# Turning decoder tiles two tiles late, and normalising four tiles of x ahead of the edges

## The chip, the cores and the metric

The kernel runs on one core of one Trainium2 chip. A core has five engines that run their own instruction lists in order and meet only at semaphores: TensorE (PE in the profile; PEld is its weight load), VectorE (DVE), ScalarE (ACT), GpSimd (POOL) and SyncE (SP, which here only issues DMA transfers). The metric is the device time of one execution in microseconds (us), the median of several runs.

## The reference, cut to what matters

Four layers, each added to x (1250 nodes x 1024 features) after a layer norm; 20,000 edges:

```
y = layernorm(x);  h = sigmoid(y @ wenc.T + benc);  h2 = h @ conv
agg = segment_sum(h2[src] * edge_weight, dst)
x = x + (agg + h @ lin.T) @ wdec.T + bdec                  # graph layer 1
y = layernorm(x);  q = round(y / (absmax(y)/127));  qr = round(rhs / (absmax(rhs)/127))
x = x + (q @ qr) * scales                                   # 8 bit layer: integer product
x1 = layernorm(x) @ W1 + b1;  gnn = x1
for k in range(4): gnn = gnn + segment_sum(norm * tanh(gnn[dst]@Wi + gnn[src]@Wj + bg) * gnn[src], dst)
x = x + concat(x1, gnn)                                     # graph layer 2
x = x + sigmoid(xr @ W_r.T) * (relu(xk @ W_k.T)**2 @ W_v.T) # channel mix, xr/xk mix y with its shift
```

## The kernel before

The 1250 nodes are 10 tiles of 125 rows (`NT`, `TN`). One big SBUF area, the arena (`arena_low`, `arena_high`), holds nearly all data, so buffer names in the profile are mostly these two; PSUM has 8 banks (`bank(i)`). Every engine's order is written out by hand, and every dependence is a semaphore wait.

**Start (0 to 46 us).** SP issues the loads: source, target and weight of the edges, then ten tiles of x into five buffers (`XIN`), with the encoder weights `wenc` in four parts between them (L366 on); from the sixth tile on it waits until a buffer has been normalised. DVE first prepares the edges (16 small operations in a chain, L582 to L597), then `first_norms` normalises tiles 0 to 3 (`EARLY`): mean and variance (L553 to L557), reciprocal (L561) of the deviation that ACT's `root` gives (L1006), and the normalised tile (L571). POOL meanwhile runs a reduction across partitions over the prepared targets (L462). DVE takes its result (L618), sets up the windows in which edges are counted (L618 to L670), makes the first four pairs of one-hot tiles (L631, L633) and normalises tiles 4 to 9. PE turns each tile (8 transposes, `turn`, L1288) and ACT copies it out of PSUM (`turned_copy`, L1021). Between these ACT clears the edge matrices in 18 pieces (`zero`, L1012; `ZEROS_AT` says after which tile). After tiles 3, 5 and 7 PE runs some products of the encoder (`BESIDE`; `dense_product`, L1315), 16 in all (`SPREAD`).

**Chunks (46 to 233 us).** The edges come in 160 chunks of 125. For each PE multiplies one-hot tiles (`chunk_product`: three matmuls at L1299, one at L1301), DVE adds the result into the edge matrices (L648), and between the chunks PE works off the rest of the 184 dense products of encoder, conv and lin (L1315, L1327, L1334): `issued(c)` spreads the 168 that are left over the 160 chunks, so eight chunks are followed by two. One dense product is two PE records.

**Aggregate (233 to 320 us).** Products with the edge matrices (L1381).

**Decoder and integer stage (320 to 520 us).** For each tile t PE runs 8 decoder products (16 records, L1404) into banks 0 and 1 or 2 and 3, then turns the rounded tile before it (`turn_q(t - 1)`, L1393, bank 4). DVE adds the input (L761), normalises (L553 to L571), takes the largest magnitude and its scale (L768 to L774). ACT rounds the tile (`round_tile`, L1086, L1091: semaphore `q_rounded`), takes the next tile's root, rounds a part of the right side (`round_rhs`) and copies the turned tile out (`q_copy`, L1102). After the last decoder tile PE runs `integer_product(t)` (16 records, L1417) into banks 0 and 1, DVE scales and adds it (L791, L796) and normalises again, PE turns the result (`turn_x`), ACT copies it (`x_copy`, L1119), and PE runs `graph_input` (16 records, L1426). From the fourth tile on this is a loop. `integer_product(t)` waits until DVE has scaled the product of tile t - 1 (`int_scaled`), since both use the same banks.

**Rest (520 to 1200 us).** Four graph steps (L1502) and the channel mix (L1530). The change does not touch them.

Of the kernel before, what the change touches and what calls it, by code (L numbers as in the profile page):

```python
# [26 lines left out]
TN = 125  # L27
# [21 lines left out]
INPUT_AT = {1: 8, 5: 9}  # L49
HI_AT = {16: 0, 18: 1}  # L50
# [10 lines left out]
ZEROS_AT = {0: (10, 11), 1: (11, 12), 2: (12, 13), 3: (13, 17), 4: (17, 18), 5: (18, 19), 6: (19, 20)}  # L61
# [3 lines left out]
BESIDE = {3: (0, 8), 5: (8, 12), 7: (12, 16)}  # L65
SPREAD = 16
# [49 lines left out]
def build(nc, x, src, dst, edge_w, wenc_t, benc, wdec_t, bdec, conv, lin_t, rhs, W1, b1, Wg, bg,  # L116
          W_ffn, mu_r, mu_k, out):
    with ExitStack() as ctx:
# [178 lines left out]

        def tile_of(a, t):

            return a[:, bass.ds(t, 1), :].rearrange("p a d -> p (a d)")  # L300
# [62 lines left out]
        def _(sp):  # L363
            move_rows(sp, e_int[:, 0, :], src, ld_edges)
            move_rows(sp, e_int[:, 1, :], dst, ld_edges)
            move_rows(sp, e_w, edge_w, ld_edges)  # L366
            wenc_k = wenc_t.rearrange("(k p) m -> p k m", p=128)
            for t in range(NT):
                if t >= XIN:
                    sp.wait_ge(ln_out, t - XIN + 1)  # L370
                move_rows(sp, xin[t % XIN], x_t[:, t, :], ld_x[t % XIN])
                if 2 <= t < 2 + WENC_PARTS:
                    i = t - 2
                    k = slice(i * KD // WENC_PARTS, (i + 1) * KD // WENC_PARTS)
                    sp.dma_start(wenc[:, k, :], wenc_k[:, k, :]).then_inc(ld_enc[i], 16)
# [172 lines left out]
        def _(dve):  # L548
# [31 lines left out]

            dve.wait_ge(ld_edges, 3 * LANDED)
# [17 lines left out]


            def first_variance(t):
                dve.wait_ge(ld_x[t % XIN], LANDED * (t // XIN + 1))
                variance(xin[t % XIN], t % 2)

            def first_norms(t0, t1):
                first_variance(t0)
                for t in range(t0, t1):
                    if t + 1 < t1:
                        first_variance(t + 1)
                    inverse_deviation(t, t % 2)  # L610
                    if t >= 2:
                        dve.wait_ge(turned, 2 * t - 2)
                    normalise(first_y[t % 2], xin[t % XIN], t % 2)

            first_norms(0, EARLY)
# [168 lines left out]
            def integer_tile(t):  # L784
                if t > 2:
                    dve.wait_ge(dots, 2 * t - 4)
                for h in range(2):
                    dve.wait_ge(int_mm, 2 * t + h + 1)
                    if t:
                        dve.wait_ge(x2_ready, 2 * t + h - 1)  # L790
                    dve.scalar_tensor_tensor(tmp[h], bank(h), lscale[0:TN, t:t + 1],  # L791
                                             rs_row[0:TN, h * HALF:(h + 1) * HALF], ALU.mult,
                                             ALU.mult).then_inc(int_scaled, 1)
                    dve.wait_ge(int_scaled, 2 * t + h + 1)
                    xh = X[:, t, h * HALF:(h + 1) * HALF]
                    dve.tensor_tensor(xh, xh, tmp[h], ALU.add).then_inc(x2_ready, 1)  # L796
# [205 lines left out]
        def _(act):  # L1002
# [14 lines left out]
            zero(POOL_ZEROS, ZEROS_AT[0][0])  # L1017
# [28 lines left out]
            root(0)  # L1046
            for t in range(NT):
                if t + 1 < NT and t + 1 != EARLY:
                    root(t + 1, (t + 1) % 2)
                for half in range(2):  # L1050
# [54 lines left out]
            for t in range(NT):  # L1105
# [5 lines left out]
                q_copy(t)  # L1111
# [170 lines left out]
        def _(pe):  # L1282
# [116 lines left out]
            for t in range(NT):  # L1399
# [7 lines left out]
                if t:  # L1407
                    turn_q(t - 1)


            def integer_product(t):
                pe.wait_ge(q_copied, t + 1)
                pe.wait_ge(int_scaled, 2 * t)
                for h in range(2):
                    for k in range(KD):
                        lhs = qT[:, bass.ds(t, 1), k, :].rearrange("p t n -> p (t n)")
                        last = pe.matmul(bank(h), lhs, qR[:, k, h * HALF:(h + 1) * HALF],  # L1417
# [20 lines left out]
            turn_q(NT - 1)  # L1438
            pe.wait_ge(dec_out, 2 * NT)
            integer_product(1)  # L1440
            turn_x(0)
            pe.wait_ge(ld_w1, 16)
            integer_product(2)
# [7 lines left out]
            def target_row(k, g):  # L1451
# [4 lines left out]
                if row >= 2:  # L1456
                    pe.wait_ge(tanh_out, (row - 1) * NT)
                if row == 1:
# [162 lines left out]
```

## Time and profile before

| | us |
|---|---|
| median of 3 runs (1198.34 to 1200.19) | 1199.87 |
| the profiled execution, its own time | 1203.14 |
| its span, from which all rows below are | 1200.8 |
| PE busy in the span | 1142.3 (95%) |
| DVE, ACT, POOL busy | 720.1, 530.3, 420.9 |

The profiled execution lies 3.3 us above the median of the runs; 2.3 us of its time lie outside the span. PE is busy nearly all the time, so a gain must come from the places where PE waits, or where its work can be moved into such a place. The page's row of PE busy tenths shows them: the first slice of 30 us is at 4, and the slices around 330 to 420 us are at 8 and 9; between and behind them PE is at 9 (90% or more).

### The profile page before, as it was taken

Reading aid. Unit: us, or ns where it says so; the run is one execution under the profiler, and the core shown is the slowest. Engines: PE = TensorE matmul, PEld = TensorE weight load, DVE = VectorE, ACT = ScalarE, POOL = GpSimd, SP = SyncE. Lnnn points to the kernel's source line nnn. Section 1 sums busy time; section 2 is a strip of 40 time slices with the busy share of each in tenths; the row PEclk is TensorE's granted clock in tenths of the full one; section 3 lists DMA queues with packets and bytes.
Section 4 is the critical chain, followed back from the end, with each engine's and each line's share of the span. In section 5 each row is a group of like instructions: output and inputs, shape, how many; then the busy total and the mean of one; then the engine's idle time right before and its main releaser. Section 6 shows DMA issues by size and latency. Waiting matters only on the chain.

```text
span 1200.8 us, 16812 instructions
## 1 busy us (share of the span) xinstructions
PE 1142.3 (95%) x5732; PEld 866.5 (72%) x5732; DVE 720.1 (60%) x1457; ACT 530.3 (44%) x1026; POOL 420.9 (35%) x394
## 2 busy tenths in 40 slices
PE   4999999999988899999999999996999999999997
PEld 2666556655434455567778777775999999999997
DVE  7788778756177767775684865727442356542222
ACT  8766667520066410254453544535443425443310
POOL 2133333462443011164353353563233232333331
PEclk8999999999999999999999999998899999999999
DMA  8100101243232200010000000000132221222225
GB/s 230 52 1 1 35 1 36 58 135 86 69 97 60 96 1 1 18 53 1 1 18 1 1 1 1 18 18 1 35 88 71 70 71 53 84 75 70 73 91 166
DMA packets 20516, 61.10 MB, mean 51 GB/s; under 512 B 2580, under 2 KB 6229, under 8 KB 20445
## 3 DMA queue, kind: packets, MB, share of 16 engines
q1 hardware_dynamic: 20445, 60.18, 17.3%
q8 instruction: 41, 0.67, 0.2%
q14 instruction: 30, 0.25, 0.1%
HBM read 55.06 MB, written 5.12 MB: 50 GB/s over the span
## 4 chain that ended last, share of the span: by engine, by line
PE 65%; issue 19%; DVE 6%; POOL 6%; ACT 3%; POOLq 0%; SPq 0%; DMA 0%; DVEq 0%; ACTq 0%
PE ps L1502 14%; PE ps L1530 14%; PE ps L1381 7%; PE ps L1426 6%; PE ps L1315 5%; PE ps L1299 4%; PE ps L1404 3%; POOL m_lo L514 3%; PE ps L1327 3%; PE ps L1334 3%; PE ps L1417 3%; POOL w_lo L519 2%; PE ps L1301 1%; DVE arena_high L571 1%; PE ps L1288 1%
## 5 line engine op out<-in xcount | busy, mean ns | idle before, releaser
L1530 PE MATMUL ps<-x_hi,w_hi 128*128 128x314 f32 (+1 forms) x768 | 240.6, 313 | 7.6 <-DVE x_lo L929 7.4
L1530 PE MATMUL ps<-x_hi,w_lo 128*128 128x314 f32 (+1 forms) x768 | 237.6, 309 | 0.0
L1530 PE MATMUL ps<-x_lo,w_hi 128*128 128x314 f32 (+1 forms) x768 | 237.3, 309 | 0.0
L519 POOL TENSOR_TENSOR w_lo<-w_raw,w_hi 128x1024 fp32r<-128x1024 f32 x48 | 115.0, 2395 | 241.7 <-ACT w_hi L1138 241.7
L514 POOL TENSOR_TENSOR m_lo<-m_scratch,m_hi 125x500 fp32r<-125x500 f32 (+1 forms) x120 | 132.2, 1111 | 160.1 <-ACT m_hi L1147 160.1
L1502 PE MATMUL ps<-g_hi,m_hi 125*125 125x512 f32 x400 | 161.1, 403 | 6.4 <-POOL m_lo L514 6.4
L1502 PE MATMUL ps<-g_lo,m_hi 125*125 125x512 f32 x400 | 159.2, 398 | 0.0
L1502 PE MATMUL ps<-g_hi,m_lo 125*125 125x512 f32 x400 | 159.2, 398 | 0.0
L1530 PEld LDWEIGHTS ps<-x_hi,w_hi 128*128 128x128 f32 x768 | 146.4, 191 | 10.6 <-DVE x_lo L929 5.5
L1530 PEld LDWEIGHTS ps<-x_lo,w_hi 128*128 128x128 f32 x768 | 147.0, 191 | 0.0
L1530 PEld LDWEIGHTS ps<-x_hi,w_lo 128*128 128x128 f32 x768 | 146.7, 191 | 0.0
L1028 ACT ACTIVATE arena_high<-arena_high 125x125 bf16<-125x125 bf16 x320 | 109.7, 394 | 46.2 <-DVE arena_high L631 43.9
L1147 ACT ACTIVATE m_hi<-m_scratch 125x500 fp32r<-125x500 f32 (+1 forms) x120 | 66.2, 552 | 133.9 <-PE ps L1502 84.2
L648 DVE TENSOR_TENSOR arena_low<-ps,arena_low 125x440 f32 x160 | 98.7, 617 | 34.1 <-PE ps L1301 22.0
L833 DVE TENSOR_TENSOR m_scratch<-ps,arena_low 125x500 f32<-125x500 f32 (+1 forms) x120 | 69.6, 587 | 79.1 <-ACT ps L1172 77.2
L472 POOL TENSOR_TENSOR arena_high<-arena_high 125x125 bf16<-125x125 bf16 x160 | 63.5, 397 | 140.9 <-DVE arena_high L631 140.9
L1299 PEld LDWEIGHTS ps<-arena_high 125*125 125x125 bf16 x480 | 58.9, 136 | 65.0 <-issue 63.6
L1502 PEld LDWEIGHTS ps<-g_hi,m_hi 125*125 125x125 f32 x400 | 75.0, 187 | 27.8 <-POOL m_lo L514 7.9
L1502 PEld LDWEIGHTS ps<-g_hi,m_lo 125*125 125x125 f32 x400 | 74.7, 187 | 19.3
L1502 PEld LDWEIGHTS ps<-g_lo,m_hi 125*125 125x125 f32 x400 | 75.0, 188 | 18.5 <-issue 0.2
L1315 PE MATMUL ps<-arena_low,arena_high 128*125 128x416 f32 (+1 forms) x192 | 85.1, 540 | 0.8 <-ACT arena_low L1021 0.8
L1381 PE MATMUL ps<-arena_low 125*125 125x416 f32 (+1 forms) x240 | 84.5, 513 | 0.7 <-ACT arena_low L1044 0.7
(156 smaller groups left out, 1815.3 us busy)
## 6 DMA issues: line engine op xcount, KB each, us to landing
w_raw<-in_W_ffn SPq DMA_DIRECT2D x48, 512.0 KB, 3.6
arena_high<-in_x SPq DMA_DIRECT2D x10, 448.0 KB
arena_high<-in_rhs SPq DMA_DIRECT2D x8, 512.0 KB, 3.7
arena_low<-in_rhs SPq DMA_DIRECT2D x8, 512.0 KB, 3.7
arena_low<-in_x SPq DMA_DIRECT2D x1, 2240.0 KB
arena_low<-in_x SPq DMA_DIRECT2D x5, 448.0 KB
out_x<-arena_low SPq DMA_DIRECT2D x1, 2240.0 KB
arena_low<-in_W SPq DMA_DIRECT2D x1, 2048.0 KB, 9.4
```

Source lines behind the costliest of these rows:

```text
L514: pool.tensor_tensor(m_lo[0:TN, p % RING, m], m_scratch[0:TN, p % RING, m], m_hi[0:TN, p % RING, m].bitcast(F32), ALU.subtract).then_inc(l ...
L519: pool.tensor_tensor(w_lo[b][:], w_raw[b][:], w_hi[b][:].bitcast(F32), ALU.subtract).then_inc(w_lo_set, 1)
L648: dve.tensor_tensor(window, bank(4 + b, 2 * NT * W).rearrange("p (a w) -> p a w", w=W), window, ALU.add).then_inc(chunk_added, 1)
L833: dve.tensor_tensor(m_scratch[0:TN, p % RING, 0:cnt * TN], tanh_slot(p, cnt * TN), counts16[:, s, t0 * TN:(t0 + cnt) * TN], ALU.mult).then ...
L1028: last = act.activation(lo_hot[b][:, p, 0:TN], lo_hot[b][:, 3, 0:TN], ACT.Copy, scale=w_part[:, p, bass.ds(c, 1)])
L1147: act.activation(m_hi[0:TN, p % RING, m], m_scratch[0:TN, p % RING, m], ACT.Copy).then_inc(hi_set, 1)
L1299: pe.matmul(bank(4 + b, NT * W), lo_hot[b][:, p, 0:TN], win_hot[b], start=(p == 0), stop=(p == 2), skip_group_check=True)
L1315: last = pe.matmul(bank(n % 4, cn), wenc[:, k, m * TN:(m + 1) * TN], xlnT[:, k, c0:c0 + cn], start=(k == 0), stop=(k == KD - 1))
L1381: last = pe.matmul(bank(a % 4, cn), h2[:, s, m * TN:(m + 1) * TN], edges[:, s, c0:c0 + cn], start=(s == 0), stop=(s == NT - 1))
L1426: last = pe.matmul(bank(input_bank(t)), xT[t % 2][:, k, :], w1[:, k, :], start=(k == 0), stop=(k == KD - 1))
L1502: last = pe.matmul(bank(t % ACCS), lhs[0:TN, slot, m], rhs_s[0:TN, s, :], start=(s == 0 and i == 0), stop=(s == NT - 1 and i == 2))
L1530: last = pe.matmul(bank(2 * b + g, cn, 128), lhs[b][:, w], rhs_s[operand][:, k, c0:c0 + cn], start=(k == 0 and j == 0), stop=(k == KD - 1 ...
```

## The change

Two independent parts.

**Start.** SP issues tiles 0 to 3 of x first, then the edges, then `wenc` parts 0 and 1, x tile 4, and part 2; part 3 after tile 5. DVE runs `first_norms(0, EARLY)` ahead of the edge preparation. ACT clears 3, 1 and 1 pieces around the first roots instead of 8 in a row, 1 after tile 0, 1 after tile 2 and 8 after tile 3. PE runs 16 encoder products after tile 3 (8 before), 4 after tiles 5 and 7 as before: 24, so the 160 that are left fall one to each chunk.

**Decoder and integer stage.** `turn_q` comes two tiles late, `q_copy` one step later on ACT, the integer product alternates between banks 0, 1 and banks 5, 6 and waits for the scaling of tile t - 2 only, and `integer_product(2)` stands ahead of `turn_x(0)` and of the wait for W1.

```
+TURN_LATE = 2
+ROOT_ZEROS = [(2, 5), (5, 6), (6, 7)]
-ZEROS_AT = {0: (10, 11), 1: (11, 12), 2: (12, 13), 3: (13, 17), 4: (17, 18), ...}
+ZEROS_AT = {0: (7, 8), 2: (8, 9), 3: (9, 17), 4: (17, 18), ...}
+WENC_AT = {3: (0, 1), 4: (2,), 5: (3,)}
-BESIDE = {3: (0, 8), 5: (8, 12), 7: (12, 16)}
-SPREAD = 16
+BESIDE = {3: (0, 16), 5: (16, 20), 7: (20, 24)}
+SPREAD = 24
...
+        def integer_bank(t, h):
+            return bank((5 if t % 2 else 0) + h)
...
-            move_rows(sp, e_int[:, 0, :], src, ld_edges)       # sync engine
-            ...
                 move_rows(sp, xin[t % XIN], x_t[:, t, :], ld_x[t % XIN])
-                if 2 <= t < 2 + WENC_PARTS:
-                    i = t - 2
+                if t + 1 == EARLY:
+                    move_rows(sp, e_int[:, 0, :], src, ld_edges)
+                    ...
+                for i in WENC_AT.get(t, ()):
...
+            first_norms(0, EARLY)                              # vector engine
             dve.wait_ge(ld_edges, 3 * LANDED)
...
-            first_norms(0, EARLY)
             dve.wait_ge(prep_max, 1)
...
-                    dve.scalar_tensor_tensor(tmp[h], bank(h), lscale[0:TN, t:t + 1],
+                    dve.scalar_tensor_tensor(tmp[h], integer_bank(t, h), lscale[0:TN, t:t + 1],
...
-            zero(POOL_ZEROS, ZEROS_AT[0][0])                   # scalar engine
+            zero(*ROOT_ZEROS[0])
             root(0)
+            zero(*ROOT_ZEROS[1])
             for t in range(NT):
                 if t + 1 < NT and t + 1 != EARLY:
                     root(t + 1, (t + 1) % 2)
+                if t == 0:
+                    zero(*ROOT_ZEROS[2])
...
-                q_copy(t)
+                if t:
+                    q_copy(t - 1)
+            q_copy(NT - 1)
...
-                if t:                                          # tensor engine
-                    turn_q(t - 1)
+                if t >= TURN_LATE:
+                    turn_q(t - TURN_LATE)
...
-                pe.wait_ge(int_scaled, 2 * t)
+                if t >= 2:
+                    pe.wait_ge(int_scaled, 2 * t - 2)
...
             integer_product(0)
-            turn_q(NT - 1)
+            turn_q(NT - 2)
             pe.wait_ge(dec_out, 2 * NT)
             integer_product(1)
+            turn_q(NT - 1)
+            integer_product(2)
             turn_x(0)
             pe.wait_ge(ld_w1, 16)
-            integer_product(2)
             graph_input(0)
...
+                if row == 0:
+                    pe.wait_ge(int_scaled, 2 * NT)             # in target_row
```

PE's order at the start, before: tile 3 is turned (`ident`, 8 transposes in two rows), then 8 encoder products follow, then tile 4.

```order
L1288 MATMUL ps<-ident,arena_high 128x125 [waits turned_out,ln_out]
L1288 MATMUL ps<-ident,arena_high 128x125 x7
L1315 MATMUL ps<-arena_low,arena_high 125x418 [waits turned_out,ld_enc0]
L1315 MATMUL ps<-arena_low,arena_high 125x418 x7
L1288 MATMUL ps<-ident,arena_high 128x125 [waits ln_out]
L1288 MATMUL ps<-ident,arena_high 128x125 x7
```

The same place now (`turn` is L1299, `dense_product` L1326):

```order
L1299 MATMUL ps<-ident,arena_high 128x125 [waits turned_out,ln_out]
L1299 MATMUL ps<-ident,arena_high 128x125 x7
L1326 MATMUL ps<-arena_low,arena_high 125x418 [waits turned_out,ld_enc0]
L1326 MATMUL ps<-arena_low,arena_high 125x418 x7
L1326 MATMUL ps<-arena_low,arena_high 125x418 [waits ld_enc1]
L1326 MATMUL ps<-arena_low,arena_high 125x418 x7
L1299 MATMUL ps<-ident,arena_high 128x125 [waits ln_out]
L1299 MATMUL ps<-ident,arena_high 128x125 x7
```

One program row here is one product. Sixteen instead of eight now stand between the turning of tile 3 and that of tile 4, and the second half waits for part 1 of `wenc`.

PE's order at the end of the decoder, before: the last decoder tile (L1404), a turned tile (`identb`, L1393), integer product 0 (L1417), a turned tile, integer product 1, `turn_x(0)` (`ident`), integer product 2, `graph_input(0)` (L1426).

```order
L1404 MATMUL ps<-arena_high,arena_low 125x512 x3
L1393 MATMUL ps<-identb,arena_high 128x125 [waits q_copied,q_rounded]
L1393 MATMUL ps<-identb,arena_high 128x125 x7
L1417 MATMUL ps<-arena_high,arena_low 125x512 [waits q_copied,int_scaled,dec_out,rq]
L1417 MATMUL ps<-arena_high,arena_low 125x512 x15
L1393 MATMUL ps<-identb,arena_high 128x125 [waits q_copied,q_rounded]
L1393 MATMUL ps<-identb,arena_high 128x125 x7
L1417 MATMUL ps<-arena_high,arena_low 125x512 [waits int_scaled,q_copied,dec_out]
L1417 MATMUL ps<-arena_high,arena_low 125x512 x15
L1288 MATMUL ps<-ident,arena_high 128x125 [waits turned_out,ln_out]
L1288 MATMUL ps<-ident,arena_high 128x125 x7
L1417 MATMUL ps<-arena_high,arena_low 125x512 [waits int_scaled,q_copied,ld_w1]
```

The same place now (decoder L1415, `turn_q` L1404, integer product L1429):

```order
L1415 MATMUL ps<-arena_high,arena_low 125x512 x3
L1404 MATMUL ps<-identb,arena_high 128x125 [waits q_copied,q_rounded]
L1404 MATMUL ps<-identb,arena_high 128x125 x7
L1429 MATMUL ps<-arena_high,arena_low 125x512 [waits q_copied,dec_out,rq]
L1429 MATMUL ps<-arena_high,arena_low 125x512 x15
L1404 MATMUL ps<-identb,arena_high 128x125 [waits q_copied,q_rounded]
L1404 MATMUL ps<-identb,arena_high 128x125 x7
L1429 MATMUL ps<-arena_high,arena_low 125x512 [waits q_copied,dec_out]
L1429 MATMUL ps<-arena_high,arena_low 125x512 x15
L1404 MATMUL ps<-identb,arena_high 128x125 [waits q_copied,q_rounded]
L1404 MATMUL ps<-identb,arena_high 128x125 x7
L1429 MATMUL ps<-arena_high,arena_low 125x512 [waits int_scaled,q_copied]
```

The three turned tiles are now tiles 7, 8 and 9 (before: 8 and 9); the first two integer products no longer wait for a scaling, and product 2 follows the turning of tile 9 at once.

## Rows read from the trace of the kernel before

**Rows 1.** Windows: span, busy by engine (PE, PEld, DVE, ACT, POOL), PEclk, DMA, GB/s

```profile
46.20:232.80 186.60, 186.19 (x978) 117.51 (x976) 152.81 (x472) 126.00 (x353) 61.98 (x156) 1.00 0.06 18
...
34.00:38.00 4.00, 3.95 (x12) 2.57 (x13) 3.86 (x10) 3.24 (x6) 0.00 (x0) 0.58 0.16 33
...
410.00:413.30 3.30, 3.30 (x10) 1.71 (x9) 2.65 (x6) 0.81 (x2) 0.00 (x0) 0.51 0.66 230
```

**Rows 2.** Timeline of PE, chunks: start, length, operation, count

```profile
46.20 0.45 PE L1299 MATMUL ps<-arena_high 125*125 125x220 bf16 x3
...
47.29 0.45 PE L1299 MATMUL ps<-arena_high 125*125 125x220 bf16 x3
...
208.40 0.44 PE L1299 MATMUL ps<-arena_high 125*125 125x220 bf16 x3
...
210.19 0.44 PE L1299 MATMUL ps<-arena_high 125*125 125x220 bf16 x3
```

**Rows 3.** Timeline of PE, decoder and integer stage

```profile
320.72 13.97 PE L1404 MATMUL ps<-arena_high,arena_low 125*125 125x512 f32 x32 [0.78 <-DVE arena_low L716]
336.83 0.61 PE L1393 MATMUL ps<-identb,arena_high 125*128 125x125 bf16 x8 [2.14 <-ACT arena_high L1091]
337.28 7.08 PE L1404 MATMUL ps<-arena_high,arena_low 125*125 125x512 f32 x16
...
344.64 7.08 PE L1404 MATMUL ps<-arena_high,arena_low 125*125 125x512 f32 x16
...
393.96 7.08 PE L1404 MATMUL ps<-arena_high,arena_low 125*125 125x512 f32 x16
...
419.03 7.13 PE L1426 MATMUL ps<-arena_low 128*125 128x512 f32 x16
```

**Rows 4.** Timeline of DVE, start of the program

```profile
4.60 0.42 DVE L582 CAST arena_high<-arena_high 125x320 f32<-125x320 int32 x1 [4.46 <-DMA arena_high<-in_edge_w]
...
9.47 0.69 DVE L553 BATCH_NORM_STATS2 st<-arena_high 125x6 f32<-125x512 f32 x1
...
20.52 0.32 DVE L618 TENSOR_TENSOR arena_high<-arena_high 125x160 f32<-125x160 f32 x1
...
27.90 0.68 DVE L553 BATCH_NORM_STATS2 st<-arena_high 125x6 f32<-125x512 f32 x1
```

**Rows 5.** DMA issues of the page: count, KB each, us to landing

```profile
w_raw<-in_W_ffn SPq DMA_DIRECT2D x48, 512.0 KB, 3.6
```

**Rows 6.** Groups of lines, 0 to 46.2 us: busy, mean ns, idle before

```profile
L1012 ACT ACTIVATE arena_low<-ones 125x1275 f32<-125x1275 f32 x18 | 21.6, 1256 | 0.0
```

**Rows 7.** Timeline of PE, start of the program

```profile
23.13 8.15 PE L1315 MATMUL ps<-arena_low,arena_high 128*125 128x418 f32 x16 [0.77 <-ACT arena_low L1021]
31.74 1.08 PE L1288 MATMUL ps<-ident,arena_high 125*128 125x125 f32 x8 [0.46 <-DVE arena_high L571]
...
35.29 4.33 PE L1315 MATMUL ps<-arena_low,arena_high 128*125 128x418 f32 x8
39.45 1.87 PE L1288 MATMUL ps<-ident,arena_high 125*128 125x125 f32 x16
```

**Rows 8.** Timeline of ACT, the copy of tile 6

```profile
40.08 1.07 ACT L1021 ACTIVATE arena_low<-ps 128x500 f32<-128x500 f32 x2 [2.63 <-PE ps L1288]
```

**Rows 9.** Timeline of POOL, its two reductions across partitions

```profile
15.07 1.64 POOL L462 PARTITION_ALL_REDUCE arena_high<-arena_high  x1 [9.97 <-issue]
...
271.55 4.59 POOL L484 PARTITION_ALL_REDUCE arena_high<-arena_high  x1 [10.38 <-DVE arena_low L738]
```

**Rows 10.** Timeline of DVE, decoder and integer stage

```profile
363.68 2.69 DVE L571 TENSOR_SCALAR arena_high<-arena_low,mv,rstd 125x1024 f32<-125x1024 f32 x1
...
414.66 0.75 DVE L791 SCALAR_TENSOR_TENSOR arena_high<-ps,lscale,arena_high 125x512 f32<-125x512 f32 x1 [0.95 <-PE ps L1417]
```

**Rows 11.** Timeline of ACT, after the last rounded tile

```profile
409.51 1.00 ACT L1102 ACTIVATE arena_low<-ps 128x1000 bf16<-128x1000 bf16 x1 [0.71 <-PE ps L1393]
...
410.77 0.29 ACT L1006 ACTIVATE std<-mv,eps 125x1 f32<-125x1 f32 x1 [0.25 <-DVE mv L557]
```

More of the change, by code:

```diff
@@ L60 @@
 POOL_ZEROS = 2
-ZEROS_AT = {0: (10, 11), 1: (11, 12), 2: (12, 13), 3: (13, 17), 4: (17, 18), 5: (18, 19), 6: (19, 20)}
+ROOT_ZEROS = [(2, 5), (5, 6), (6, 7)]
+ZEROS_AT = {0: (7, 8), 2: (8, 9), 3: (9, 17), 4: (17, 18), 5: (18, 19), 6: (19, 20)}
 WEIGH_AT = {7: (0,), 8: (1,), 9: (2, 3)}
@@ L363, in _ @@
         def _(sp):
-            move_rows(sp, e_int[:, 0, :], src, ld_edges)
-            move_rows(sp, e_int[:, 1, :], dst, ld_edges)
-            move_rows(sp, e_w, edge_w, ld_edges)
             wenc_k = wenc_t.rearrange("(k p) m -> p k m", p=128)
@@ L371, in _ @@
                 move_rows(sp, xin[t % XIN], x_t[:, t, :], ld_x[t % XIN])
-                if 2 <= t < 2 + WENC_PARTS:
-                    i = t - 2
+                if t + 1 == EARLY:
+                    move_rows(sp, e_int[:, 0, :], src, ld_edges)
+                    move_rows(sp, e_int[:, 1, :], dst, ld_edges)
+                    move_rows(sp, e_w, edge_w, ld_edges)
+                for i in WENC_AT.get(t, ()):
                     k = slice(i * KD // WENC_PARTS, (i + 1) * KD // WENC_PARTS)
@@ L579, in then, with first_variance, first_norms @@
                 dve.wait_ge(prep, count[0])
+            def first_variance(t):
+                dve.wait_ge(ld_x[t % XIN], LANDED * (t // XIN + 1))
+                variance(xin[t % XIN], t % 2)
+            def first_norms(t0, t1):
+                first_variance(t0)
+                for t in range(t0, t1):
+                    if t + 1 < t1:
+                        first_variance(t + 1)
+                    inverse_deviation(t, t % 2)
+                    if t >= 2:
+                        dve.wait_ge(turned, 2 * t - 2)
+                    normalise(first_y[t % 2], xin[t % XIN], t % 2)
+            first_norms(0, EARLY)
             dve.wait_ge(ld_edges, 3 * LANDED)
@@ L598, in _ @@
                     rest = left
[L601 to L613, printed above, removed]
-            first_norms(0, EARLY)
             dve.wait_ge(prep_max, 1)
@@ L1406, in _ @@
                     last.then_inc(dec_mm, 1)
-                if t:
-                    turn_q(t - 1)
+                if t >= TURN_LATE:
+                    turn_q(t - TURN_LATE)
             def integer_product(t):
                 pe.wait_ge(q_copied, t + 1)
-                pe.wait_ge(int_scaled, 2 * t)
+                if t >= 2:
+                    pe.wait_ge(int_scaled, 2 * t - 2)
                 for h in range(2):
@@ L1416, in integer_product @@
                         lhs = qT[:, bass.ds(t, 1), k, :].rearrange("p t n -> p (t n)")
-                        last = pe.matmul(bank(h), lhs, qR[:, k, h * HALF:(h + 1) * HALF],
+                        last = pe.matmul(integer_bank(t, h), lhs, qR[:, k, h * HALF:(h + 1) * HALF],
                                          start=(k == 0), stop=(k == KD - 1))
```

## The prediction, made before the run

> **What bounds the kernel now.** I read the windows first, stage by stage, and then the timelines of the two stretches that the change touches. In the chunk stage PE is busy 186.19 of 186.60 us at granted clock 1.00, and DVE only 152.81 [rows 1]: there every product taken off PE shortens the stage, and nothing else does. At the start PE has little to do and the stage ends when the tenth tile is turned; the first chunk begins at 46.20 [rows 2]. In the decoder PE is again the bound, but it stands at several of the turned tiles, where the bracket names ACT's rounding (2.14 of idle time at the first) [rows 3]. The profiled execution took 1203.14, 3.27 above the median 1199.87; all terms are differences, so I take them off both.
>
> **Chunk stage: eight products fewer.** A chunk with one dense product lasts 47.29 - 46.20 = 1.09, one with two 210.19 - 208.40 = 1.79 [rows 2]. A product costs 0.70 and eight chunks lose one: 8 x 0.70 = 5.6. DVE, the next engine, needs 152.81 / 160 = 0.96 per chunk, below 1.09, so all of it counts; I leave 5.0 as the lower end, for the hand-over to the aggregate, and 5.7 as the upper.
>
> **The start.** The eight products are not gone, they stand ahead of tile 4 now. What this costs depends on when DVE and PE get there.
>
> DVE before: waits until 4.60 for the edges, prepares them until 9.47 (4.87), does four tiles until 20.52 (11.05) and the set-up until 27.90 (7.38), where tile 4 begins [rows 4]. Now it waits for tile 0 of x instead. That landing is not in the trace; the nearest row is a load of 512 KB that lands 3.6 after its issue [rows 5], and the first issue is at about 0.7, so 4.3 (estimate; 3.8 to 5.3 as bounds). The next tiles follow at 512 KB / 230 GB/s = 2.2 each at the slowest rate in the rows [rows 1], less than a quarter of the 11.05 per tile, so they hide behind DVE. Then 4.3 + 11.05 + 4.87 + 7.38 = 27.6. Some of the 11.05 were waits for ACT's roots, which now come after three cleared pieces (1.2 each [rows 6]) instead of eight, so I take 27.1: DVE is 0.8 earlier at tile 4.
>
> PE before: its first encoder product came 2.6 after tile 3 was normalised (20.52 to 23.13), and eight took 8.15, part of it at the low clock [rows 4, 7]. Tile 3 is normalised at 27.1 - 7.38 - 4.87 = 14.9 now; 2.6 more, and up to one cleared piece that stands on ACT in front of the copies, give 17.5 to 18.7. Sixteen products last 8.15 + 8 x 0.70 = 13.75, so tile 4 is turned at 31.3 to 32.5; before, 31.74 [rows 7]. So the eight moved products fill a hole that is just long enough; DVE's edge work is the cover. If it is shorter than I think, each product beyond it costs 0.70.
>
> Behind tile 5, four products took 39.45 - 35.29 = 4.16 instead of 2.8, at granted clock 0.58 [rows 1, 7], and ACT stood 2.63 for the tile behind them [rows 8]. Now PE comes to them from 13.75 us of products. If its clock is then 1.00, this gives 1.4; tile 5 itself is no longer late on DVE (0.8) and turned at the higher clock (about 0.3). Sum 2.5 for the first chunk: 43.7. Bounds: 0, if the block is late, and 4, if the whole of ACT's wait goes too. ACT clears eight pieces after tile 3 (9.6) before the root of tile 4; that ends near 28, when DVE has just taken the variance at 28.5, so it costs nothing, but only by half a microsecond.
>
> **The reduction on POOL.** It ran from 15.07 after 9.97 of "issue" [rows 9]; its input was there three small operations after 4.60. Now the input comes at about 15.9. The second reduction, much later, also had 10.38 idle before it, but started when DVE released it [rows 9]: whatever fills these 10 us runs while the instruction waits for its data. So it starts at 15.9, ends at 17.6, and DVE asks for it at 14.9 + 4.87 = 19.8: no cost. The Trainium skill (GPSIMD Engine Reference, section 2.1 Instruction dispatch) says that the first call of a freshly loaded kernel pays about 6 us on top of the wait for its event; the second reduction here shows no such charge. By that rule it ends at 15.9 + 6 + 1.6 = 23.5, 3.7 after DVE asks, and the time below would be 1189.0 (an estimate from that page).
>
> **The decoder.** Without waits one tile takes 344.64 - 337.28 = 7.36, of which the turned tile is 0.45, so 6.91 for the products. Tiles 0 and 1 end at 320.72 + 13.82 = 334.54, and PE stands until 336.83: 2.29. From 337.28 to 393.96 seven tiles need 51.52 and take 56.68: 5.16 lost [rows 3]. Turning two tiles late gives each rounding one more period of 7.36, over three times the longest wait, so the 7.45 go. One turned tile fewer (0.45) stands ahead of the last decoder product. It ends at 400.87 - 7.9 = 393.0.
>
> From there to `graph_input(0)` it was 419.03 - 400.87 = 18.16 [rows 3], a path on DVE and ACT: last tile normalised and scaled, two integer products scaled and normalised, the second root, the copy. What changes on it: DVE waited 0.95 for integer product 1 [rows 10], which now runs early in banks of its own: gone. But the copy of tile 8 now stands on ACT behind the rounding of tile 9, so the copy of tile 9 comes one copy later (1.00), and the root behind it had 0.25 to spare [rows 11]: 0.75 more. So 18.0: `graph_input(0)` starts at 411.0, 8.1 earlier. The new waits (`int_scaled` of two tiles before) are met long before. The loop behind it is PE's own and does not change.
>
> One thing is given back. Before, PE stood about 3 us ahead of turned tile 9, and the granted clock was then 0.51 for 3.3 us [rows 1]; that lay over integer product 1, and cost only the 0.95. Now PE has its integer products done by 406.5 and stands some 4 us right before `graph_input(0)`, so I expect the same 3.3 us within it, on the path: 3.3 x 0.49 = 1.6. The Trainium skill (TensorE: Matmul & The Clock Gate, section HAM oscillation) says the same: a wait between two bursts lets the clock be gated, and the next burst starts at the low level. By it the gain here is 6.5, without it 8.1. Stage: 6.5, bounds 4.5 (below) and 9.0.
>
> **Sum.** 5.6 + 2.5 + 6.5 = 14.6: 1203.14 - 14.6 = 1188.5 for the profiled execution, 1199.87 - 14.6 = 1185.3 for the median. The bounds add up to 5.7 + 4 + 9 = 18.7 (1181.2) and 5.0 + 0 + 4.5 = 9.5 (1190.4).
>
> **Rivals.**
> - *POOL's reduction is exposed.* If the 9.97 begin only when the data is there, it ends at 15.9 + 9.97 + 1.64 = 27.5, 7.7 after DVE asks. The first chunk goes to 51.4, and 14.6 - 7.7 = 6.9 is left: 1193.0. For: the first reduction shows "issue" and no releaser. Against: the second. With the skill's 6 us as its mild form. Chance 0.10.
> - *DVE becomes the decoder's bound.* POOL's work beside it stretches some normalisations from 0.81 to 2.69 [rows 10]. DVE's tile of about 6 us then takes 7.9, above 7.36; four such tiles would cost 4 x 0.5 = 2.0, and the last decoder tile comes late: 12.6 gained, 1187.3. Against: PE has two tiles of lead, and the next plain tile makes up for it. Chance 0.13.
> - *The low clock holds from the start on: the slower side.* If the encoder products all run at 1.2 GHz, sixteen take 22.4 and not 13.75, and the eight behind them 5.6 more: 14.25 lost, 1199.6, no change. If it holds on into the chunks, every microsecond there costs a half: past 5 us of it the kernel is slower by more than 0.2%; 10 us make 1204.6. For: the clock was 0.58 on just such products [rows 1]. Against: both times it rose while products ran, and the chunk stage shows 1.00. Chance 0.03 for no change, 0.04 for slower.
> - *The moved products are not hidden*, since `wenc` comes behind x and the edges: part of the bounds of the start.
>
> **How the numbers follow.** Forecast 0.70, POOL 0.10, DVE 0.13, clock 0.07. The likeliest time is 1185.3, its own range 1181 to 1190.5; POOL's case lies at 1193.0, of which I take in a part: 1180.5 to 1192. What this kernel's measurement can tell from no change is about 0.2%, 2.4 us. Faster by more: 0.70 + 0.10 + 0.13 = 0.93; within: 0.03; slower: 0.04.
>
> **What would show it.** Right: chunks at 1.09 without the eight of 1.79, the first chunk near 43.7, the last decoder products ending near 393 less the start's gain of 8.1, no wait at the turned tiles before the last, PE idle some 4 us before `graph_input(0)` and a granted clock near 0.5 in it. Wrong: the reduction's row later than 18, a wait of DVE for it, the encoder products after tile 3 longer than 14 us, DVE's sums late by whole tiles in the decoder.

## The result and the profile after

The changed kernel takes 1191.88 us (median; 1191.45 to 1192.39), the kernel before beside it 1200.03 (1198.34 to 1200.23): ratio 0.9935, 95% interval 0.9918 to 0.9953. Measured once more, among the experiments, the ratio was 0.9926 (0.9914 to 0.9938). The forecast was 1185.3, a gain of 14.6: the direction is right, but only 8.15 us were gained, and the time is 6.6 us above the forecast and above the upper bound of its sum (1190.4). In the profiled executions the span fell from 1200.8 to 1190.4, by 10.4; by stage:

| stage (on PE) | before | after | gain | forecast |
|---|---|---|---|---|
| start to first chunk | 46.20 | 47.95 | -1.75 | 2.5 |
| first chunk to aggregate | 187.35 | 181.86 | 5.49 | 5.6 |
| aggregate to decoder | 87.17 | 87.46 | -0.29 | 0 |
| decoder to `graph_input(0)` | 98.31 | 89.79 | 8.52 | 8.1 |
| `graph_input(0)` to `graph_input(1)` | 11.28 | 14.01 | -2.73 | -1.6 |
| from there to the end | 770.49 | 769.33 | 1.16 | 0 |

The timeline of PE at the start of the changed kernel (start, length, engine, line, operation; in brackets the idle time before and its releaser) answers to [rows 2, 7]:

```profile
18.57 11.46 PE L1326 MATMUL ps<-arena_low,arena_high 128*125 128x418 f32 x32 [1.80 <-ACT arena_low L1027]
32.19 1.07 PE L1299 MATMUL ps<-ident,arena_high 125*128 125x125 f32 x8 [2.16 <-DVE arena_high L578]
34.51 1.93 PE L1299 MATMUL ps<-ident,arena_high 125*128 125x125 f32 x8 [1.24 <-DVE arena_high L578]
36.23 5.13 PE L1326 MATMUL ps<-arena_low,arena_high 128*125 128x418 f32 x8
41.20 1.87 PE L1299 MATMUL ps<-ident,arena_high 125*128 125x125 f32 x16
...
47.95 0.45 PE L1310 MATMUL ps<-arena_high 125*125 125x220 bf16 x3
```

The sixteen products (x32, two matmuls each) end at 30.03. PE then stands 2.16 until DVE has normalised tile 4, turns it in 1.07 and stands again for 1.24. Tile 5 and the four products behind it are slow: 41.20 - 36.23 = 4.97 for the four, against 4.16 before [rows 7] and the 2.8 forecast. The windows of the same stretch, and one over the chunks (columns as in [rows 1]), show why:

```profile
32.00:34.00 2.00, 1.07 (x8) 0.84 (x8) 1.93 (x6) 1.13 (x3) 0.00 (x0) 0.94 0.44 121
34.00:36.00 2.00, 1.50 (x7) 1.50 (x8) 1.93 (x6) 1.64 (x3) 0.00 (x0) 0.50 0.48 141
...
38.00:40.00 2.00, 2.00 (x4) 0.95 (x3) 1.74 (x5) 0.39 (x2) 0.00 (x0) 0.50 0.03 8
40.00:42.00 2.00, 2.00 (x11) 1.27 (x11) 0.84 (x3) 0.17 (x1) 0.00 (x0) 0.86 0.00 0
...
47.95:229.20 181.25, 180.63 (x962) 114.51 (x960) 152.64 (x472) 125.73 (x354) 62.27 (x156) 1.00 0.06 18
```

PEclk is 0.50, the lower level of 1.2 GHz, from 34 to 40. The last line is the chunk stage: PE full at 1.00, 181.25 where it was 186.60 [rows 1].

DVE and POOL at the start answer to [rows 4, 9]:

```profile
4.91 0.69 DVE L560 BATCH_NORM_STATS2 st<-arena_high 125x6 f32<-125x512 f32 x1 [4.77 <-DMA arena_high<-in_x]
...
15.56 0.32 DVE L605 CAST arena_high<-arena_high 125x320 f32<-125x320 int32 x1
...
16.75 0.65 DVE L610 TENSOR_SCALAR arena_high<-arena_high 125x160 f32<-125x160 f32 x1
17.43 0.51 DVE L611 TENSOR_SCALAR arena_high<-arena_high 125x160 f32<-125x160 f32 x1
...
21.00 0.33 DVE L624 TENSOR_TENSOR arena_high<-arena_high 125x160 f32<-125x160 f32 x1
...
28.35 0.68 DVE L560 BATCH_NORM_STATS2 st<-arena_high 125x6 f32<-125x512 f32 x1
```

```profile
16.57 1.27 POOL L469 PARTITION_ALL_REDUCE arena_high<-arena_high  x1 [11.57 <-DVE arena_high L607]
```

DVE reaches tile 4 at 28.35, 0.45 later than before [rows 4], not 0.8 earlier. The reduction starts when its data is there and DVE never waits for it.

PE in the decoder and behind it answers to [rows 3]:

```profile
317.27 20.84 PE L1415 MATMUL ps<-arena_high,arena_low 125*125 125x512 f32 x48 [0.78 <-DVE arena_low L722]
...
398.43 0.60 PE L1404 MATMUL ps<-identb,arena_high 125*128 125x125 bf16 x8 [1.00 <-ACT arena_low L1111]
...
402.32 1.02 PE L1299 MATMUL ps<-ident,arena_high 125*128 125x125 f32 x8
407.06 9.87 PE L1438 MATMUL ps<-arena_low 128*125 128x512 f32 x16 [3.72 <-ACT arena_low L1130]
```

Three tiles run through (48 matmuls), no turned tile waits until the last, and then PE stands 3.72 before `graph_input(0)`, which lasts 9.87 and not 7.13 [rows 3]. Its window, of the changed kernel:

```profile
406.00:412.00 6.00, 4.94 (x6) 2.16 (x7) 5.33 (x10) 1.21 (x3) 0.00 (x0) 0.50 0.00 1
```

ACT just before (same kernel) tells what the 3.72 are:

```profile
399.96 0.28 ACT L1012 ACTIVATE std<-mv,eps 125x1 f32<-125x1 f32 x1
405.67 0.29 ACT L1012 ACTIVATE std<-mv,eps 125x1 f32<-125x1 f32 x1 [5.42 <-DVE mv L564]
405.87 1.04 ACT L1130 ACTIVATE arena_low<-ps 128x500 f32<-128x500 f32 x2
```

Turned tile 0 of x is ready at 403.3, but ACT's order has the root of tile 1 ahead of the copy, and that root waits for DVE until 405.67.

### The profile page after: what moved, and what is told of

It is laid out like the page before. It is cut to its first block, busy times and chain, and to the rows that moved or that the text cites. A ratio compares the mean times of both kernels' runs of the same rounds, so it can differ in the third digit from the quotient of the medians.

```text
span 1190.4 us, 16813 instructions
## 1 busy us (share of the span) xinstructions
PE 1137.8 (96%) x5732; PEld 864.0 (73%) x5732; DVE 722.1 (61%) x1457; ACT 530.5 (45%) x1026; POOL 421.6 (35%) x394
## 4 chain that ended last, share of the span: by engine, by line
PE 66%; issue 20%; POOL 6%; DVE 5%; ACT 2%; DMA 0%; POOLq 0%; DVEq 0%; SPq 0%; ACTq 0%
PE ps L1545 14%; PE ps L1517 13%; PE ps L1392 7%; PE ps L1438 6%; PE ps L1415 6%; PE ps L1326 5%; PE ps L1310 4%; POOL m_lo L521 3%; PE ps L1338 3%; PE ps L1345 3%; POOL w_lo L526 2%; PE ps L1429 2%; PE ps L1312 1%; PE ps L1299 1%; DVE arena_high L787 1%
## 5 line engine op out<-in xcount | busy, mean ns | idle before, releaser
L1326 PE MATMUL ps<-arena_low,arena_high 128*125 128x416 f32 (+1 forms) x192 | 82.7, 531 | 1.8 <-ACT arena_low L1027 1.8
```

Source lines behind the costliest of these rows:

```text
L1326: last = pe.matmul(bank(n % 4, cn), wenc[:, k, m * TN:(m + 1) * TN], xlnT[:, k, c0:c0 + cn], start=(k == 0), stop=(k == KD - 1))
```

## The experiments

Shares of the time are ratios to the kernel before on the same chip, with the 95% interval; the changed kernel had 0.9935 and 0.9926.

**The two halves apart.** First the new start with the old decoder (the core of the diff; ACT's copies and PE's order behind the decoder go back with it):

```diff
-                if t >= TURN_LATE:
-                    turn_q(t - TURN_LATE)
+                if t:
+                    turn_q(t - 1)
...
-                        last = pe.matmul(integer_bank(t, h), lhs, qR[:, k, h * HALF:(h + 1) * HALF],
+                        last = pe.matmul(bank(h), lhs, qR[:, k, h * HALF:(h + 1) * HALF],
```

> The new start (four tiles of x first, 24 spread products) with the decoder of before. If the chunk stage gives its 5.5 us and the start loses 1.75 (reading of the two traces), the time is 1200.0 - 3.7 = about 1196.3, the first chunk at 47.9. The prediction's terms (5.6 + 2.5) would give 1191.9 with the first chunk at 43.7. If the new start and the new decoder act on each other, for example through the clock, the two halves do not add up to the 8.15 of the whole change.

Measured: 0.9974 (0.9959 to 0.9989). Span 1197.1, 3.2 to 3.7 below the two profiled executions of before (1200.3, 1200.8). The chunk stage again takes 181.86, but the first chunk came at 46.52 and not at the expected 47.9, with the same code ahead of it as in the changed kernel. PE's rows:

```profile
36.26 3.68 PE L1324 MATMUL ps<-arena_low,arena_high 128*125 128x418 f32 x8
...
46.52 0.45 PE L1308 MATMUL ps<-arena_high 125*125 125x220 bf16 x3
```

The four products took 3.5 here, not 4.97: the low clock left sooner. So how much the start loses differs between executions.

Then the old start with the new decoder (the same hunks the other way round):

> The old start with the new decoder and integer products. The first chunk stays at 46.2 and the chunk stage at 186.6. By the two traces the decoder part gives 5.8 up to the second graph input, so about 1194.2; the prediction had 6.5, 1193.5. graph_input(0) again comes after about 3.7 us of idle PE and lasts 9.7 at the low clock; if its length had to do with the new start, it would last 6.9 here and the gain be 8.5.

Measured: 0.9939 (0.9925 to 0.9954), span 1194.6, 5.7 to 6.2 below before. `graph_input(0)`:

```profile
410.89 10.05 PE L1434 MATMUL ps<-arena_low 128*125 128x512 f32 x16 [3.72 <-ACT arena_low L1126]
```

It stands 3.72 and runs at the low clock here too, so this loss belongs to the decoder's half. The two gains in span add up to 8.9 to 9.9; the whole gained 9.9 to 10.4 and, in a second execution (1191.6), 8.7 to 9.2. So the halves add up within the spread (in ratios 0.87% against 0.65 and 0.74%, with intervals of 0.12 to 0.18 on each side); nothing shows that they act on each other.

**More products in the hole.** The changed kernel with 20 products after tile 3:

```diff
-BESIDE = {3: (0, 16), 5: (16, 20), 7: (20, 24)}
+BESIDE = {3: (0, 20), 5: (20, 24)}
```

> As the changed kernel, but 20 of the 24 products stand after tile 3, four after tile 5, none after tile 7. Theory A: the clock fell because PE stood idle 2.16 us before tile 4, since 16 products are too short. With 20 they end at about 32.9, tile 4 follows without an idle stretch, the clock stays at 1.00, the four products after tile 5 take 2.9 instead of 5.0 and the first chunk comes at about 45.2, 2.7 earlier: 1189.2. Theory B: only DVE's late set-up holds the start (0.45) and the low clock comes whatever stands there, as before the change: tile 4 is turned 0.7 later, the products after tile 5 take 4 to 5 again, the first chunk stays at 47 to 48.6: 1191 to 1192.6.

Measured: 0.9909 (0.9889 to 0.9928). PE:

```profile
19.84 14.27 PE L1326 MATMUL ps<-arena_low,arena_high 128*125 128x418 f32 x40 [1.36 <-ACT arena_low L1027]
33.95 2.10 PE L1299 MATMUL ps<-ident,arena_high 125*128 125x125 f32 x16
35.89 2.97 PE L1326 MATMUL ps<-arena_low,arena_high 128*125 128x418 f32 x8
...
45.45 0.45 PE L1310 MATMUL ps<-arena_high 125*125 125x220 bf16 x3
```

Theory A holds: no idle stretch, clock 1.00 throughout, the four products in 2.8, first chunk at 45.45 and not 47.95. But it is still not the 43.7 of the forecast: here PE waits for DVE at tiles 7, 8 and 9 (0.67, 1.36 and 0.64).

**ACT's copy ahead of the root.**

```diff
             root(2 * NT)
-            root(2 * NT + 1)
             x_copy(0)
+            root(2 * NT + 1)
```

> As the changed kernel, but ACT copies turned tile 0 of x before it takes the root of tile 1 (for which it stood until 405.67). Theory A (ACT's order holds the path, and the clock follows the idle stretch): the copies run at 403.3, graph_input(0) starts at about 404.4 after 1.2 us of idle PE instead of 3.72, its clock stays at 1.00 and it lasts 6.9 to 7.0: its end moves from 416.9 to 411.4 and the kernel to 1186.4. Theory B (the clock falls anyway, since PE has little behind it): start at 404.4 but 9.7 long, 2.7 gained, 1189.2. Theory C (the stretch behind is bound by DVE, not PE): the gain is waited out later, 1191.9.

Measured: 0.9889 (0.9871 to 0.9906). ACT and PE:

```profile
403.24 1.07 ACT L1130 ACTIVATE arena_low<-ps 128x500 f32<-128x500 f32 x2 [2.70 <-PE ps L1299]
405.96 0.29 ACT L1012 ACTIVATE std<-mv,eps 125x1 f32<-125x1 f32 x1 [1.65 <-DVE mv L564]
```

```profile
404.45 7.10 PE L1438 MATMUL ps<-arena_low 128*125 128x512 f32 x16 [0.82 <-ACT arena_low L1130]
...
415.70 7.03 PE L1438 MATMUL ps<-arena_low 128*125 128x512 f32 x16
```

Theory A: `graph_input(0)` starts 86.89 after the decoder (89.79 with the root first) and lasts 7.10; `graph_input(1)` follows after 11.25, not 14.01. That is 2.9 + 2.8 = 5.7 from two swapped lines, and up to the graph stage it is kept: from `graph_input(1)` to the first product there it takes 90.18 in both kernels. The graph stage and what follows then take 680.40 and not 679.18, so about 4.5 remain; the ratios agree with that (0.9889 against 0.9926 and 0.9935, 4.4 to 5.5 us). The last section comes back to this.

**The hole filled with work.** An integer product moves into the hole; ACT's order stays:

```diff
             turn_x(0)
+            integer_product(3)
             pe.wait_ge(ld_w1, 16)
             graph_input(0)
             turn_x(1)
             for t in range(3, NT):
-                integer_product(t)
+                if t + 1 < NT:
+                    integer_product(t + 1)
```

> As the changed kernel, but integer product 3 (3.45 us of PE) stands ahead of graph_input(0) instead of behind it, and each later one a turn earlier; ACT's order and with it the start of graph_input(0) stay. Theory A (the idle stretch of 3.72 lets the clock fall): idle PE is 0.3 there, graph_input(0) starts 89.8 after the decoder as before but lasts 7.0 instead of 9.9, graph_input(1) follows after 11.3 instead of 14.0, 2.8 gained. At the end of the loop one integer product less stands before the last graph inputs, up to 3.4 more if PE and not the path over DVE and ACT bounds it there: 0.988 to 0.991 of before. Theory B (graph_input's own load, not the idle stretch, brings the clock down): 9.7 long again, no gain in the first part: 0.991 to 0.9935.

Measured: 0.9882 (0.9868 to 0.9895).

```profile
402.58 3.64 PE L1429 MATMUL ps<-arena_high,arena_low 128*125 128x512 bf16 x16 [0.15 <-DVE arena_high L797]
406.15 7.10 PE L1438 MATMUL ps<-arena_low 128*125 128x512 f32 x16
```

`graph_input(0)` starts as late as in the changed kernel (89.80 after the decoder) and yet lasts 7.10: theory A again. Same start, same work, only PE's idle time differs, so the idle time is what brings the clock down there. One integer product less at the end of the loop saves 2.3 more: from `graph_input(1)` to the graph stage it takes 87.85 instead of 90.18.

**DVE's rows of later chunks behind tile 9** (on the kernel with 20 products):

```diff
-            for c in range(SLOTS):
-                hots(c, c)
+            hots(0, 0)
             first_norms(EARLY, NT)
+            for c in range(1, SLOTS):
+                hots(c, c)
```

> As the kernel with 20 and 4 products, but DVE writes the one-hot rows of chunks 1 to 3 (1.4 us of the 1.9 ahead of tile 4) behind tile 9 instead of ahead of tile 4. Theory A (once the clock holds, DVE's path from tile 4 to tile 9 sets the first chunk): tile 4's variance begins at about 27.4 instead of 28.8 and the first chunk comes at 43.9 to 44.2 instead of 45.45; chunks 1 to 3 are not late. Theory B (PE, or ACT's cleared pieces and roots, set it): first chunk stays within 0.5 of 45.45, or chunks 1 to 3 wait for their rows and lose what was gained. Against before 0.990 by A, 0.991 to 0.992 by B.

Measured: 0.9897 (0.9882 to 0.9913), first chunk at 45.56: by the first chunk theory B, by the ratio theory A. DVE did come to tile 4 2.0 earlier, and gave it back at tile 6 (first fence, DVE); behind that the clock fell once more (second, PE):

```profile
26.79 0.69 DVE L560 BATCH_NORM_STATS2 st<-arena_high 125x6 f32<-125x512 f32 x1
...
36.48 0.16 DVE L568 RECIPROCAL rstd<-std 125x1 f32<-125x1 f32 x1 [2.15 <-ACT std L1013]
```

```profile
39.86 1.07 PE L1300 MATMUL ps<-ident,arena_high 125*128 125x125 f32 x8 [0.91 <-DVE arena_high L578]
42.18 3.59 PE L1300 MATMUL ps<-ident,arena_high 125*128 125x125 f32 x16 [1.24 <-DVE arena_high L578]
```

PE turned tile 4 only after its 20 products (33.42), ACT copied it then, and the root of tile 6 stands behind that copy and a cleared piece. That part is theory B. But tiles 8 and 9 were turned in 3.59, where tiles 4 and 5 of this run took 1.87, at a granted clock of 0.63 and 0.52 from 42 to 46. In the run with 20 products the first chunk came 1.78 after DVE began the normalised tile 9 (43.67 to 45.45); here that was at 42.97, so without the low clock it would have come at about 44.75 (an estimate). The run does not settle the two theories.

**The same with 16 products, and the copy ahead of the root.** The last two diffs on the changed kernel:

> ACT's copy ahead of the root, products 16, 4 and 4 as in the changed kernel, and the one-hot rows of chunks 1 to 3 behind tile 9. With 20 products these late rows gained nothing, since PE turned tile 4 only at 33.4 and ACT's root of tile 6 stood behind the copy of tile 4 (2.15 of waiting on DVE). Theory A: with 16 products PE turns tile 4 at about 31.3, DVE's 1.4 us pass through, and the first chunk comes at 43.8 to 44.5, close to the 43.7 of the prediction; ratio 0.984 to 0.987. Theory B: ACT (copies, cleared pieces and roots in one order) paces tiles 6 to 9 whatever DVE does: 45 to 45.7, ratio 0.987 to 0.989.

Measured: 0.9858 (0.9836 to 0.9881), 1186.29 us: below both compared kernels, and the lowest ratio here, though its interval overlaps those of the three others that mend `graph_input(0)`. PE:

```profile
20.11 11.46 PE L1327 MATMUL ps<-arena_low,arena_high 128*125 128x418 f32 x32 [1.21 <-ACT arena_low L1028]
31.43 1.08 PE L1300 MATMUL ps<-ident,arena_high 125*128 125x125 f32 x8
...
34.65 2.97 PE L1327 MATMUL ps<-arena_low,arena_high 128*125 128x418 f32 x8
...
44.20 0.45 PE L1311 MATMUL ps<-arena_high 125*125 125x220 bf16 x3
```

Theory A: DVE earlier and 16 products fit each other; the clock stays at 1.00 from 30 to 42 and the first chunk comes at 44.20, half a microsecond from the forecast's 43.7. This is what the forecast assumed, DVE at tile 4 early enough for the hole (27.58 here, 27.1 there), though it took another edit of DVE's order to get it. That the products then end at 31.57, as reckoned (31.3 to 32.5), is in part luck: they begin 1.4 later than reckoned and take 2.3 less.

**20 products and the copy** (the two diffs above together):

> The changed kernel with both mends: 20 and 4 products after tiles 3 and 5, and ACT's copy of turned tile 0 ahead of the root of tile 1. If they are independent, the first chunk lies at 45.5, graph_input(0) 86.9 after the decoder and 7.0 long, and the ratio to before is 0.985 to 0.988 (copy alone 0.9889 with a start that kept its clock by chance; the changed kernel's start costs up to 2.5 us more when it does not). If the copy alone already gave all there is, 0.989.

Measured: 0.9878 (0.9856 to 0.9900), within the range, and `graph_input(0)` came 86.89 after the decoder and lasted 7.10, as expected; but the first chunk was late again, at 47.25, though the clock column shows 1.00:

```profile
20.08 16.02 PE L1326 MATMUL ps<-arena_low,arena_high 128*125 128x418 f32 x40 [1.21 <-ACT arena_low L1027]
```

The 20 products took 16.02 here, 14.27 above. So their number alone does not settle the start; the last section has the reason.

**Only the order of the start undone**: the new decoder and 24 spread products, but the edges first:

```diff
-BESIDE = {3: (0, 8), 5: (8, 12), 7: (12, 16)}
-SPREAD = 16
+BESIDE = {3: (0, 16), 5: (16, 20), 7: (20, 24)}
+SPREAD = 24
```

(on the old start with the new decoder)

> The 24 spread products and the new decoder, but the edges loaded and prepared ahead of the four tiles, as before the change: only the order of the start is undone. Tile 3 is normalised at 20.5 and its products begin at 23.4; sixteen end at about 35 to 36.8, tiles 4 and 5 follow without an idle stretch, so the clock stays up, and the first chunk comes at about 48 to 49. If so, the new order of the start is worth 0.5 to 3 us, and with the chunk stage (5.5) and the decoder (5.9 of span) the ratio is 0.992 to 0.9945. If the order is worth nothing, the first chunk is at 46 to 47.5 and the ratio that of the changed kernel, 0.9926 to 0.9935.

Measured: 0.9945 (0.9923 to 0.9966).

```profile
23.44 14.53 PE L1322 MATMUL ps<-arena_low,arena_high 128*125 128x418 f32 x32 [0.77 <-ACT arena_low L1026]
37.81 1.87 PE L1295 MATMUL ps<-ident,arena_high 125*128 125x125 f32 x16
...
49.72 0.50 PE L1306 MATMUL ps<-arena_high 125*125 125x220 bf16 x3
```

The sixteen products then hold up tile 4 until 37.81, and the first chunk comes at 49.72, both later than expected. Against 45.4 to 47.95 with the tiles first, that is 1.8 to 4.4 later. But the sixteen took 14.53 here, 3.07 more than at full clock, which is the slow beginning that the last section describes. Against the two executions of the new order that began slowly too (45.70, 45.36) the order is worth 4.0 to 4.4; at full clock from the start the first chunk would come at about 46.7 (an estimate, 49.72 - 3.07), within the 46.52 to 47.95 of the new order's executions with a hole. So the moved products are not hidden without the new order in this execution; what the order is worth in general is not shown. The ratio does not tell it either: its interval overlaps those of the changed kernel, and of the run with the old start and 16 spread products (0.9939).

**Both kernels once more**, for the spread between executions:

> The changed kernel once more, for the spread of the same code between executions. If the low clock ahead of the first chunk is set by where PE's work falls in each execution, and not by the code alone, the first chunk lies anywhere from 45.5 (granted clock 1.00 all the way, as in the run that copies before the root) to 48; graph_input(0) is again at the low clock, since its idle stretch of 3.7 us is longer. If the first chunk is at 47.9 to 48.0 again, the start is slower by itself. Ratio to before 0.9935 again, within 0.002.

Measured: 0.9926, first chunk at 47.10, `graph_input(0)` 10.14 long. Neither 45.5 nor 47.9: the code fixes neither the idle stretch before tile 4 (1.37 here, 2.16 above) nor what the low clock takes behind it (the four products took 3.79 here, 4.97 above).

> The kernel before once more, for its profile: its first one lasted 1203.1 against a median of 1200. If that excess was an accident of the one execution, this span is nearer 1198 and the difference lies in stages whose granted clock differs; if a profile always adds 3 us, the span is again near 1200.8.

Measured: first chunk at 46.17, span 1200.3, profiled time 1202.18 with a median of 1202.22 beside it. So a profile does not always add 3 us; that the first one stood 3.1 above its median belonged to that execution or that set of runs; why is open.

## Why the prediction was wrong

Of the sum's three terms only the start left its bounds (0 to 4): the chunk stage gave 5.49 (5.0 to 5.7) and the decoder with `graph_input(0)` 8.52 - 2.73 = 5.79 (4.5 to 9.0).

- **The chunk stage, 5.6: right** (5.49; from the first chunk to the aggregate it took 181.86 or 181.87 in eight of the ten kernels' executions with 24 spread products, 182.04 and 182.19 in the other two).
- **"DVE is 0.8 earlier at tile 4": the step that failed first.** It was 0.45 later, 1.25 off: tile 0 of x landed at 4.91 (4.3 taken), and the edges took 21.00 - 15.56 = 5.44 instead of 4.87, because two operations took 0.65 and 0.51 (their neighbours 0.24) while POOL's reduction ran from 16.57 to 17.84. The four tiles (10.65) and the set-up (7.35) came out as reckoned, though DVE stood 0.61 for tile 1 of x, which was to hide. The edge work behind the tiles now lies beside the reduction; that was not in the sum. The same two operations are slow in all nine executions of the new order, and no edge operation of that size is slow in the four of the old one, where the reduction lies beside other work (read from the traces, not tried by itself).
- **"So the eight moved products fill a hole that is just long enough": failed with it.** Sixteen were to take 13.75, from a row of which part ran at the low clock; at 1.00 they take 11.46. They end at 30.03 instead of 31.3 to 32.5, and DVE comes later: a hole of 2.16.
- **"If its clock is then 1.00, this gives 1.4": the condition was not met.** The clock fell over tile 5 and its four products, which lost 0.8 against before instead of winning 1.4. The hole need not be long for that: of the thirteen profiled executions the clock fell at this place in the six in which PE stood before tile 4, for 0.46 (the kernel before) to 2.25, and again 1.24 before tile 5, and in none of the seven in which the products reached up to tile 4. The run with 20 products without a hole (2.8 for the four) and the best kernel show the step as right where its condition holds. Start: 2.5 forecast, -1.75 in the first profile. Over the five executions of this very start (47.95, 47.10, 46.52, 45.70, 45.36) against three of the old one (46.20, 46.17, 46.57) it is about nothing, 46.53 against 46.31.
- **POOL's reduction hidden: right.** It starts with its data, 11.57 of idle time before it and none behind the release. In the four executions of the old order its data was there at about 5.6 and it started at 14.4 to 15.1; in the nine of the new order it starts with its data, at 16.5 to 17.3. So whatever fills that time ran beside the wait, as predicted. The Trainium skill (GPSIMD Engine Reference, section 2.1 Instruction dispatch) has a charge of about 6 us on a first call, on top of the wait; this trace shows none (it lasts 1.27 from its release).
- **The decoder, 8.1: right** (8.52 here; with the new decoder alone 8.07 and 8.52 against the two profiles of before). DVE did not become its bound, and the low clock did not hold into the chunks.
- **The clock in `graph_input(0)`: right in kind, 2.73 and not 1.6.** I took the 3.3 us of low clock from before; it lay at 0.50 from 406 to 412. The Trainium skill (TensorE: Matmul & The Clock Gate, section HAM oscillation) says that a long wait between bursts brings the clock down; the two runs that shorten the idle stretch to 0.82 and fill it agree: both keep 1.00. I had counted on the wait, but had not seen that ACT's order made it. If the 1.16 that came back behind `graph_input(1)` belongs to it (last section), its net price is 1.6; that this is the number forecast is luck, since nothing was forecast to come back.
- **The rest of the forecast's miss.** Spans: 14.6 forecast, 10.4 measured. Of the 4.2 between them the start makes 4.25, the clock in `graph_input(0)` 1.13, the aggregate stage 0.29 and the chunks 0.11; 0.42 came back in the decoder and 1.16 behind `graph_input(1)`. The medians differ by 8.15, 2.25 less than the spans: I took all terms off a median that stood 3.27 below its profile, and that excess did not come back in the second profile.

## What to carry to other kernels

Work moved into a hole must fit it on both sides: too much delays what follows, and too little leaves an idle stretch. In all six starts here with such a stretch the burst behind it ran at the lower clock, and four products took 3.5 to 5.0 instead of 2.8. Take a piece's length from a row at the clock that it will have, and the hole's from the engine that ends it, with what will now run beside it. And look at the queue of the engine that releases a wait: here two instructions in the wrong order on ACT cost 5.7 us up to the next graph input and some 4.5 in the whole, over half of what the whole change brought (8.15). And compare several executions before a start is called slow: the same code gave its first chunk between 45.36 and 47.95.

## What was not expected of the hardware

- **The same code gets the low clock or not.** Twenty short matmuls (`degrees`) stand in the aggregate stage, and in five of the thirteen executions the clock fell behind them; PE is full in both traces below. There one window reads, in the changed kernel's first and second execution:

```profile
258.00:262.00 4.00, 4.00 (x26) 3.22 (x26) 2.33 (x2) 1.06 (x1) 0.03 (x1) 1.00 0.55 184
```

```profile
258.00:262.00 4.00, 4.00 (x20) 2.74 (x20) 1.48 (x2) 1.06 (x1) 0.00 (x0) 0.80 0.47 134
```

  The stage took 87.46 and 89.14: 1.7 us by the clock alone, with the same instructions. Equal waits do not settle it either: with late rows PE stood 0.91 and 1.24 around tile 7 and the clock fell; with both mends it stood 0.90 and 1.24 there, and the clock stayed at 1.00.
- **A low clock in `graph_input(0)` goes with a shorter rest.** From the first product of the graph stage to the end the kernel took 679.2 to 679.3 in the five executions in which `graph_input(0)` lasted 9.87 to 10.17, and 680.3 to 680.6 in the eight in which it lasted 7.10 to 8.55. In all eight the clock fell in that rest for one to three short stretches that the five do not have. The same ten microseconds, 80 behind the first product, with the copy ahead of the root and in the changed kernel:

```profile
585.88:595.88 10.00, 8.19 (x29) 6.18 (x28) 9.67 (x25) 5.46 (x10) 3.24 (x3) 0.83 0.15 52
```

```profile
591.25:601.25 10.00, 7.83 (x37) 5.95 (x35) 9.67 (x25) 5.44 (x10) 3.23 (x3) 1.00 0.16 52
```

  So about 1.2 of the 2.7 that the low clock costs in `graph_input(0)` came back each time, and the runs that mend it keep that much less. Why the two go together is open.
- **A clock column of 1.00 where there is no record.** In the run with both mends the first products lasted twice as long as later ones, though the column reads 1.00 there (line L1326, from 19.5 to 23.5 and then to 30; minimum, median and maximum in ns):

```profile
L1326 PE MATMUL ps<-arena_low,arena_high x5: 822/902/1030, 20.1 to 23.0; 128*125 128x418 f32 x5
```

```profile
L1326 PE MATMUL ps<-arena_low,arena_high x20: 512/514/822, 23.0 to 30.0; 128*125 128x418 f32 x20
```

  Those are the durations of the low level. The column also reads 1.00 where a trace holds no record of the clock, and here the records begin only at 23.61, just where the matmuls become short. It is the same in four more executions, whose records begin inside the block, at 23.41 to 29.62 (the copy alone, the integer product ahead, the new decoder alone, the edges first); in the eight others they begin before it. So early in a program the durations tell the clock, not the column. Where the block of the new order starts slowly, it ends 1.7 to 1.8 us later (13.15 and 13.28 for sixteen in the run with the copy alone and in the one with the integer product ahead), closes the hole before tile 4, and the clock then stays up: these two have the first chunk at 45.70 and 45.36, while the three starts whose sixteen took 11.46 and left a hole have it at 46.52 to 47.95. With 20 products the same slow beginning only makes the block too long (47.25). What decides when the clock first rises is open: the idle time before the block was 1.21 in the three slow ones and 1.21 to 1.80 in the six others of this order.
